# Two attentions' openings rearranged: which engine copies, splits and loads, and one more mask written by ScalarE

### What is the reference?

```python
def _L0_xattn_ref(query, key, value, mask, ...):
    Q = (query @ w_q.T + b_q).reshape(B, Sq, 16, 16).transpose(0, 2, 1, 3)
    K = (key @ w_k.T + b_k)...; V = (value @ w_v.T + b_v)...
    scores = jnp.einsum('bhqd,bhkd->bhqk', Q, K) / sqrt(16)
    scores = jnp.where(mask[:, None, :, :] == 0, -1e30, scores)
    return (softmax(scores) @ V, heads joined) @ w_o.T + b_o

def _L1_xattn_ref(q, encoder_k, encoder_v, encoder_attention_mask, wo_w, wo_b):
    # no projections: q, k, v are split into heads as they are
    scores = jnp.einsum('bhqd,bhkd->bhqk', qh, kh) + encoder_attention_mask
    return relu((softmax(scores) @ vh, heads joined) @ wo_w.T + wo_b)

x = x + _L0_xattn_ref(_layernorm(x), ctx, ctx, mask0, ...)
x = x + _L0_ffn_ref(_layernorm(x), ...)      # 8 experts, best 2
x = x + _L1_xattn_ref(_layernorm(x), ctx, ctx, mask1, ...)
x = x + _L1_ffn_ref(_layernorm(x), ...)      # products of values rounded to fp4
```

### Which lines change?

The layer norms run in three parts (blocks 0-1, 2-3, 4-7) in place of four quarters. The turned x of the first attention is copied to SBUF by ScalarE instead of VectorE. The first keys are split by GpSimd instead of VectorE, before anything else that it does with data; its mask conversions move behind block 1, its split of the context behind all blocks. The loads of the opening are issued by ScalarE (x, the weights of the query and the key inputs stay in SyncE's queue), the stores by SyncE. The second part of block n - 1 is written after the normalisation of block n + 2 and before the copy of block n + 1. All 24 units of the maxima of block 0 stand among blocks 4 to 7 (5, 6, 6 and 7 units) instead of 12; they are cut and turned before the six units of block 1. In the bodies, the mask of one more score unit of every five is written by ScalarE: j = 2 in the first attention, j = 0 in the second.

```diff
+LN_PARTS = [slice(0, QUARTER), slice(QUARTER, 2 * QUARTER), slice(2 * QUARTER, NT)]
...
-        c = slice(q * QUARTER, (q + 1) * QUARTER)
+        c = LN_PARTS[q]
...
@@ make_queries
-        e.wait_ge(measured, (q + 1) * QUARTER)
-        ln_vector(e, q)
+
+    def norms(e, i):
+        e.wait_ge(measured, LN_PARTS[i].stop)
+        ln_vector(e, i)
 
     def normalise(e, n):
-        e.wait_ge(norm_ready, n // 2 + 1)
+        e.wait_ge(norm_ready, min(n // 2, 2) + 1)
...
         for c in range(KC):
-            e.tensor_copy(xnT[:, n % 2, c, :], tp[n % 2][:, c, :]).then_inc(xnT_ready, 1)
+            e.activation(xnT[:, n % 2, c, :], tp[n % 2][:, c, :], ACT.Copy).then_inc(xnT_ready, 1)
...
@@ attention
-    FILLED = [u for u, (_, j) in enumerate(UNITS2) if j == -1 or (exact_mask and j == 2)]
+    FILLED = [u for u, (_, j) in enumerate(UNITS2) if j in ((-1, 0, 2) if exact_mask else (-1, 2))]
...
-        AMONG = {n: FIRST_UNITS[3 * (n - 4):3 * (n - 3)] for n in range(4, NB)}
+        AMONG = {4: FIRST_UNITS[0:5], 5: FIRST_UNITS[5:11], 6: FIRST_UNITS[11:17], 7: FIRST_UNITS[17:24]}
...
-            return raw2[:, n % 2, :]
+            return raw2[:, n % 2, :] if exact_mask else M2[:, 0, n % 2, :]
...
@@ block.sync
             if projected:
                 q_weights(e, *projection)
-            load_mask1(0, 0)
-            e.wait_ge(rest_clear, 1)
-            load_mask2(0, 0)
-            e.dma_start(wo[:], woT.rearrange("(c p) t -> p c t", p=P)).then_inc(w_loaded, 16)
-            e.dma_start(bos[:], bo.partition_broadcast(P)).then_inc(w_loaded, 16)
             if with_keys:
                 store_values(e)
                 store_key_parts(e, 0)
-                q_store(e, 0)
-                e.wait_ge(keys_stored, 48)
-                load_keys(0)
...
-            q_store(e, 1)
-            q_wait_stored(e, 0)
-            load_first_queries(0)
-            q_store(e, 2)
-            load_mask1(1, 1)
-            load_mask2(0, 1)
-            q_store(e, 3)
-            q_wait_stored(e, 1)
-            load_first_queries(1)
-            for n in range(4, NB):
+            for n in range(NB):
                 q_store(e, n)
-            if with_keys:
-                store_key_parts(e, 1)
...
             store_max(0, 0)
+            if with_keys:
+                store_key_parts(e, 1)
...
@@ block.gpsimd
-            convert1(0, 0, 0)
-            convert2(0)
+            if with_keys:
+                split_keys(e)
             for n in range(NB):
                 q_third_part(e, n)
-                if n == 1 and with_keys:
-                    split_context(e)
+                if n == 1:
+                    convert1(0, 0, 0)
+                    convert2(0)
             spread_values(0)
             convert1(1, 0, 1)
+            if with_keys:
+                split_context(e)
@@ block.tensor
             write_banks()
+            turn_max(0, 0, 0)
             for m, v in FIRST_UNITS[AMONG_COUNT:]:
                 pass1(m, v)
-            turn_max(0, 0, 0)
@@ block.scalar
             q_normalise(e, 1)
+            load_mask1(e, 0, 0)
+            e.wait_ge(rest_clear, 1)
+            load_mask2(e, 0, 0)
+            if projected:
+                q_context(e, 0)
             for n in range(NB):
-                if n % 2 == 0 and n // 2 + 1 < 4:
-                    q_ln_scalar(e, n // 2 + 1)
+                if n == 0:
+                    q_ln_scalar(e, 1)
+                if n == 2:
+                    q_ln_scalar(e, 2)
                 if n + 2 < NB:
                     q_normalise(e, n + 2)
+                if n >= 1:
+                    q_second_part(e, n - 1)
+                if projected and n + 1 < NB:
+                    q_context(e, n + 1)
                 q_first_part(e, n)
-                q_second_part(e, n)
+                if n == 1:
+                    if with_keys:
+                        e.wait_ge(keys_stored, 48)
+                    load_keys(e, 0)
+                    e.wait_ge(v_clear, 3)
+                    if with_keys:
+                        e.wait_ge(values_stored, 16 * 2 * B)
+                    load_values(e, 0)
+                    e.dma_start(wo[:], woT.rearrange("(c p) t -> p c t", p=P)).then_inc(w_loaded, 16)
+                    e.dma_start(bos[:], bo.partition_broadcast(P)).then_inc(w_loaded, 16)
+                if n in (2, 3):
+                    q_wait_stored(e, n - 2)
+                    load_first_queries(e, n - 2)
+                if n == 5:
+                    load_mask1(e, 1, 1)
+                    load_mask2(e, 0, 1)
+            q_second_part(e, NB - 1)
@@ block.vector
             q_measure(e, 0)
-            if with_keys:
-                split_keys(e)
-            if projected:
-                q_context(e, 0)
+            q_norms(e, 0)
+            q_measure(e, 1)
+            q_norms(e, 1)
             for n in range(NB):
-                if n % 2 == 0 and n // 2 + 1 < 4:
-                    q_measure(e, n // 2 + 1)
-                if projected and n + 1 < NB:
-                    q_context(e, n + 1)
                 q_remainder(e, n)
+                if n == 0:
+                    q_measure(e, 2)
+                if n == 1:
+                    q_measure(e, 3)
+                    q_norms(e, 2)
                 for m, v in AMONG.get(n, []):
                     maxima(m, v)
+            cut_max(0, 0, 0)
             for m, v in FIRST_UNITS[AMONG_COUNT:]:
                 maxima(m, v)
-                if (m, v) == (0, NU1 - 1):
-                    cut_max(0, 0, 0)
```

More of the change, by code:

```diff
@@ L172, with layer_norm_parts @@
 QUARTER = NT // 4
-def layer_norm_quarters(nc, sb, sem, stats):
+LN_PARTS = [slice(0, QUARTER), slice(QUARTER, 2 * QUARTER), slice(2 * QUARTER, NT)]
+def layer_norm_parts(nc, sb, sem, stats):
     total, gap, spread, var, sd, inv = (sb(n, [P, NT]) for n in ("ln_total", "ln_gap", "ln_spread", "ln_var", "ln_sd",
@@ L347, in make_queries @@
     src = [PS[:, 2:4], PS[:, 4:6]] if projected else tp
-    rstd, shift, norm_ready, ln_vector, ln_scalar = layer_norm_quarters(nc, sb, sem, stats)
+    rstd, shift, norm_ready, ln_vector, ln_scalar = layer_norm_parts(nc, sb, sem, stats)
     x_loaded = [sem(f"x_loaded{q}") for q in range(4)]
@@ L449, in third_part @@
                         ALU.subtract).then_inc(part2, 1)
-    return load_weights, store, wait_stored, measure, normalise, turn, context, project, first_part, remainder, second_part, \
+    return load_weights, store, wait_stored, measure, norms, normalise, turn, context, project, first_part, remainder, second_part, \
         third_part, ln_scalar, x_loaded, xnT_ready, rest_ready
@@ L500, in attention @@
         projected, with_keys = projection is not None, key_inputs is not None
-        (q_weights, q_store, q_wait_stored, q_measure, q_normalise, q_turn, q_context, q_project, q_first_part,
+        (q_weights, q_store, q_wait_stored, q_measure, q_norms, q_normalise, q_turn, q_context, q_project, q_first_part,
          q_remainder, q_second_part, q_third_part, q_ln_scalar, x_loaded, q_turned, q_rest) = make_queries(
@@ L541, in attention @@
         FIRST_UNITS = [(0, v) for v in range(NU1)] + [(1, v) for v in range(LEAD)]
-        AMONG = {n: FIRST_UNITS[3 * (n - 4):3 * (n - 3)] for n in range(4, NB)}
+        AMONG = {4: FIRST_UNITS[0:5], 5: FIRST_UNITS[5:11], 6: FIRST_UNITS[11:17], 7: FIRST_UNITS[17:24]}
+        assert AMONG[NB - 1][-1] == (0, NU1 - 1)
         AMONG_COUNT = sum(len(units) for units in AMONG.values())
@@ L566, in wait_bank, with load_first_queries, load_queries, load_mask1 @@
                 e.wait_ge(exp_done, G - 2)
+        def load_first_queries(e, n):
+            for r, (qi, _) in enumerate(PAIRS):
+                e.dma_start(QS[r * DK:(r + 1) * DK, n, :, :],
+                            query_parts[qi].rearrange("(h d) t -> d h t", d=DK)[:, :, bass.ts(n, BLK)]
+                            ).then_inc(q_first[n], 16)
+        def load_queries(e, n, k, g):
+            for r, (qi, _) in enumerate(PAIRS):
+                e.dma_start(QS[r * DK:(r + 1) * DK, k, 4 * g:4 * g + 4, :],
+                            query_parts[qi].rearrange("(h d) t -> d h t", d=DK)[:, 4 * g:4 * g + 4,
+                                                                                bass.ts(n, BLK)]
+                            ).then_inc(q_loaded[k][g], 16)
+        def load_mask1(e, n, k):
+            e.dma_start(raw1[:, k, :, :], mask[bass.ts(n, TPB)].rearrange("t p s -> p t s")
+                        ).then_inc(raw1_loaded[k], 16)
+        def load_mask2(e, b, k):
+            e.dma_start(raw2[:, k, :], maskT[b, 0:KM, k * BLK:(k + 1) * BLK]).then_inc(raw2_loaded[k], 16)
+            for j in range(4):
+                e.dma_start(raw2r[32 * j:32 * j + KR, k, :], maskT[b, KM:SK, k * BLK:(k + 1) * BLK]
+                            ).then_inc(raw2_loaded[k], 16)
+        def load_keys(e, b):
+            for r, (_, kj) in enumerate(PAIRS):
```

(17 more changed lines are left out.)

### What does the profiler show before the change?

One profiled execution on the slowest core, in us unless ns is written; L12 is line 12 of the kernel. 1 busy time (PEld: TensorE's weight loads), 2 busy tenths in 40 slices (PEclk: granted clock), 3 DMA queues, 4 the chain that ended last, 5 costly groups with the idle time before them and its releaser, 6 DMA issues. The chain is left out here.

```text
span 1511.5 us, 26830 instructions
## 1 busy us (share of the span) xinstructions
PE 1272.8 (84%) x7317; PEld 930.8 (62%) x7345; DVE 1010.0 (67%) x3853; ACT 679.1 (45%) x1243; POOL 521.4 (34%) x541
## 2 busy tenths in 40 slices
PE   4656899996833999999999823699999959999997
PEld 2323455554832888888888712355555448999996
DVE  4657688853487455555555444778887269999996
ACT  1433677774204333323332234377777744444442
POOL 3322345431033445544544432213343312332331
PEclk8786999998566999999999955599999979999999
DMA  6876353301652233333333279333341000000000
GB/s 208 139 149 192 93 124 97 84 18 36 241 177 68 44 51 49 49 52 51 49 49 53 41 189 204 80 78 96 89 102 47 2 1 11 18 16 17 18 19 18
DMA packets 123150, 117.82 MB, mean 78 GB/s; under 512 B 25476, under 2 KB 112428, under 8 KB 123052
## 3 DMA queue, kind: packets, MB, share of 16 engines
q1 hardware_dynamic: 109228, 97.76, 25.2%
q0 software_dynamic: 13824, 18.88, 7.7%
HBM read 78.42 MB, written 37.39 MB: 77 GB/s over the span
## 5 line engine op out<-in xcount | busy, mean ns | idle before, releaser
L1051 DVE CUSTOM_DVE_ANT_0 a_PS<-a_PS,a_raw 128x154 f32<-128x154 f32 x1024 | 293.1, 350 | 84.6 <-PE a_PS L790 78.4
L1018 ACT ACTIVATE a_E<-a_PS 128x512 f32<-128x512 f32 x320 | 189.6, 595 | 69.5 <-PE a_PS L829 42.8
L790 PEld LDWEIGHTS a_PS<-a_K,a_QS 96*128 96x128 bf16 x1024 | 84.2, 103 | 168.0 <-DVE a_rmax L1051 88.6
L790 PE MATMUL a_PS<-a_K,a_QS 96*128 96x154 bf16 x1024 | 143.2, 248 | 44.4 <-DVE a_rmax L1051 39.3
L1644 POOL DMA_INDIRECT acc_dram<-e_y,e_row_out x72 | 113.9, 1583 | 168.4 <-DVE e_y L1778 159.9
L1051 DVE DVE_READ_ACCUMULATOR2_ANT a_rmax<- 128x1 f32 x1024 | 145.7, 142 | 0.0
L1706 PE MATMUL e_yp<-m_W,e_hidT 128*128 x576 | 136.4, 380 | 0.8 <-ACT e_hidT L1741 0.8
L1706 PEld LDWEIGHTS e_yp<-m_W,e_hidT 128*128 128x128 f32 x576 | 103.8, 190 | 12.3 <-issue 1.0
L1687 PE MATMUL e_h<-e_W1high,e_xgT 128*128 x288 | 109.5, 421 | 1.0 <-DVE e_xgT L1764 1.0
L1687 PE MATMUL e_h<-e_W2high,e_xgT 128*128 x288 | 102.5, 396 | 6.8 <-DVE e_W2low L1758 6.8
L829 PE MATMUL a_PS<-a_QS,a_K 99*128 99x512 bf16 x256 | 101.1, 395 | 2.3 <-issue 1.0
(11 more groups left out here) (269 smaller groups left out, 2945.1 us busy)
## 6 DMA issues: line engine op xcount, KB each, us to landing
a_QS<-query_parts SPq DMA_DIRECT2D x288, 64.0 KB, 2.4
query_parts<-a_parts SPq DMA_DIRECT2D x16, 768.0 KB, 4.8
a_QS<-query_parts SPq DMA_DIRECT2D x24, 256.0 KB, 11.2
a_raw<-in_mask SPq DMA_DIRECT2D x16, 308.0 KB, 4.0
X<-in_x SPq DMA_DIRECT2D x4, 1024.0 KB, 11.6
W<-in_w1T SPq DMA_DIRECT2D x8, 512.0 KB, 7.8
xn_dram<-r_xn SPq DMA_DIRECT2D x8, 512.0 KB, 3.1
m_W<-in_w2T SPq DMA_DIRECT2D x8, 512.0 KB, 9.9
```

The lines of the kernel that those rows point to most:

```text
L790: mm = e.matmul(S1[:, v % 2, i * SK:(i + 1) * SK], QS[0:ROWS, k, h, t * P:(t + 1) * P], K[0:ROWS, b % 2, h, :], start=(i == 0), stop=True, ...
L1018: e.activation(E[:, g % 2, j + 1, :], S2[:, G % 3, :], ACT.Exp).then_inc(exp_done, 1)
L1051: mx = e.tensor_tensor_reduce(s, s, M1[:, k, t, :], 1.0, -3e38, ALU.add, ALU.max, rmax[:, k, t, h:h + 1])
```

### How long did it take before?

| | us |
|---|---|
| median of 3 runs | 1515.19 (1512.01 to 1522.41) |
| profiled execution | 1513.33 |
| its span | 1511.5 |
| opening and body of the first attention | 0 to 132, 132 to about 335 |
| opening and body of the second attention | 870 to 972, 972 to about 1205 |
| busy in the span: PE, VectorE, ScalarE, GpSimd | 1272.8, 1010.0, 679.1, 521.4 |

### Did it help?

The edit hardly moved the run time (-0.39%).

Over 20 runs each the changed kernel took 1508.8 us (1500.94 to 1513.11) and the kernel before 1513.0 us (1508.19 to 1522.41). The ratio is 0.9961, with a 95% interval of 0.9949 to 0.9973: 0.4% faster by the ratio, which is some 6 us (the two medians lie 4 us apart), where 1488 us and a gain of 27 us were forecast. The forecast's range, 1470 to 1508 us, does not hold the median.

What follows compares the result with a forecast made beforehand. The wait chain was taken to set the openings, with no engine full; in the bodies PE was busy 29.77 and 29.93 of 30 us. Sum: 1515 - 2 - 10 - 5 - 10 = 1488 us, range 1470 to 1508.

Steps and rivals of the forecast that it cites:

- The masks: Both attention bodies: 32 and 64 mask matmuls leave PE, ScalarE gets 32 copies in each; 5 and 10 us faster.
- the discount for the rotating banks: Bodies: three banks rotate and copies delay the next scores, so 7 and 15 us of PE are taken as 5 and 10.
- The first opening: 0 to 132 us: gains less ScalarE's added copies (10 us), load issues and longer PE rounds, netted to -2 us.
- The norms in three parts: Openings: earlier norms, with GpSimd's later context split, remove most of PE's 11 us wait for x normalised.
- The step that failed in the second opening: 870 to 972 us: loads in another queue should remove ScalarE's store wait, within a forecast net of -10 us.
- the store wait: Openings: ScalarE stands 9.69 us for a query store sharing a queue with waiting query loads; another queue should remove it.
- The other gain forecast there: Of 18 units of maxima after the last block, 12 go among the blocks and six are hidden behind the cut.
- The price of the loads in ScalarE's queue: Openings: ScalarE issues 37 loads at 0.66 us each, costing 15 to 25 us an opening.
- wait for the maxima: Openings, after the last block: 18 units of maxima run, 13.84 us in ScalarE's wait for the turned maxima.

### Why was the prediction wrong?

The forecast was 1488 us, 27 us less than before: 15 from the masks of the two bodies, 12 from the openings. By the ratio of 0.9961 some 6 us were measured. Two misses of about 10 us each make the difference. The second opening gained 0.1 us instead of 10. The first body grew by 4.9 us instead of shrinking by 5, because PE stood 9.7 us longer for late queries. What gain is left comes from the masks: with them alone put back, the kernel is 0.6% slower than before. What was right and what was not:

**The masks, forecast -5 and -10 us: right in size.** PE was busy 29.8 of 30 us in the bodies and ScalarE had 8 of 30 free, so 32 and 64 matmuls were traded for 32 copies of 0.60 us in each body. With the masks alone put back the bodies grew by 5.3 and 9.5 us and the kernel took 1523.66 us, 1.0063 of before against 0.9961. That is 0.15 to 0.17 us net for each matmul, against 0.22 to 0.25 us of PE estimated before the discount for the rotating banks. Whether the rest is that discount or a cheaper matmul is not shown; the sum came out either way.

**The first opening, forecast -2 us: right in size, by luck.** It went from 133.1 to 131.0 us as the sum of two larger changes: the eight blocks of tokens took 7.5 us longer, and the tail of maxima behind them took 9.6 us less. The norms in three parts did help, as forecast: PE's waits for x normalised fell from 19.2 to 7.7 us. But its waits for the copies of the turned x, now ScalarE's, rose from 2.0 to 9.6 us, and ScalarE stood 9.3 us for a store where it had stood for none.

**Left out of the forecast, and the main cause of the gain lost in the first attention: the late split of the context.** Its parts are not needed until the second attention, and the prediction counted the move only as a relief for the norms. But SyncE's queue waits for those parts to be stored before it issues the 4 MB of expert weights, and behind the weights stand the queries of block 2. The weights left at 139.2 instead of 130.9 us, and PE stood 14.4 us for the queries instead of 4.7. With only the split and the store of its parts put earlier, that wait fell to 5.5 us, the first body from 239.7 to 230.3 us, and the kernel to 1500.65 us, 0.9903 of before. By the ratios that is some 9 of the missing 21 us.

**The step that failed in the second opening, forecast -10 us, measured -0.1: the store wait and its cause.** The prediction said that ScalarE stood 9.69 us for a store "because the stores share a queue with the waiting query loads", and that with the loads in another queue this wait should go. The shared queue was not the cause. In the kernel before, that store was issued 0.02 us after its last part was cut, and it then took 13.6 us to land among query loads that had already been issued. In the changed kernel, with the loads in ScalarE's queue, ScalarE's waits for stores rose from 11.1 to 19.0 us: the store of block 1 was issued 0.02 us after its parts were ready, at 920.11 us, behind query loads issued from 915.00 us on, and landed 12.3 us later. The DMA engines moved 102 to 128 GB/s while the queries were loaded and 380 to 391 GB/s for the stores once the loads were through. The change also made this store ready later, by cutting the second of a block's three parts behind a later normalisation: it was ready 35.0 us after the opening began, against 28.4 us before. With that order alone put back, the waits for stores fell to 6.6 us.

The other gain forecast there came. With all maxima of block 0 among the blocks, the tail of the opening, from the last cut of a block to the end, shrank by 9.3 us. The blocks grew by 9.2 us and used it up. With half of the units put back behind the blocks, the blocks were 4.4 us shorter with the same waits for stores, so that much is the price of the units among them. What made up the other 4.8 us is not shown; the waits for stores, 7.9 us longer in total, are a likely part of it.

It is not shown that the store waits set the opening's length. With the second part cut earlier, 12.4 us of these waits went, and the second opening was 1.5 us longer (1515.68 us, 0.9998 of before), with 10 us more of ScalarE standing among its DMA issues. When the second query load came three blocks later, the wait moved from block 5 to block 7 and the opening stayed at 94.9 us. Both fit a fixed amount of transfer that the blocks pay for in one place or another, and both fit a chain of engines in which the waits are partly slack. An opening with one of the loads left out would tell; there is no such run, so this stays open.

**The price of the loads in ScalarE's queue, forecast at 15 to 25 us an opening, was far too high in the changed kernel.** The issues ran beside ScalarE's work, as rows with overlapping times show: `ACTq L588` starts at 31.05 us, within a normalisation that runs from 31.02 us for 0.60 us. ScalarE's own idle time put down to issues was 1.9 us in the second opening. It depends on the order of the work: with the second part cut earlier it was 11.8 us. This error hid the one on the store wait. Added up in full, the terms named for the second opening (9.7 us of store wait, 13.8 us of wait for the maxima, 15 to 25 us of issues) give -8.5 to +1.5 us and not -10; had the issues been priced at 1.9 us, the same terms would have given -22 us.

**The unchanged stages, forecast 0, differ by 5.2 and 1.8 us in the two profiles.** The experts' stage, with 5.2 us, is taken up below. These are profiles of one execution each; how much of the measured ratio they are is not settled.

### What carries over to other kernels?

When work that nobody needs soon is moved to the end, look for what its result gates: a queue that waits in order holds everything behind it, here 4 MB of weights and then the queries that the busiest engine was about to need. Before a transfer is given a queue of its own, compare the time at which its data were ready with the time at which it was issued: here they lay 0.02 us apart, and the delay was in the transfer itself. And a wait that vanishes in an experiment is a gain only if the stretch gets shorter.

### What did the runs show of the hardware?

The experts' stage, the same code in all kernels, took 509.3 to 515.5 us. Its length went with the time that PE was busy for the same 2198 matmuls. The whole stage in the kernel before and in the changed one:

```profile
367.84:877.16 509.32, 437.73 (x2198) 371.44 (x2198) 284.35 (x939) 149.82 (x270) 206.53 (x174) 0.90 0.34 75
```

```profile
370.64:885.11 514.47, 441.21 (x2198) 374.87 (x2198) 284.24 (x939) 149.83 (x270) 206.56 (x174) 0.89 0.34 74
```

So 3.5 of the 5.2 us are PE's busy time. Over all eight profiles it ran from 437.3 us (a stage of 509.3 us) to 442.9 us (515.5 us). Much of it is the granted clock of TensorE in the first 20 us. The windows of the kernel before, of the changed one, and of the one with the query load three blocks later:

```profile
367.84:387.84 20.00, 14.48 (x83) 14.18 (x84) 10.45 (x53) 13.74 (x26) 0.00 (x0) 0.59 0.41 142
```

```profile
370.64:390.64 20.00, 14.48 (x69) 14.17 (x69) 8.49 (x38) 12.04 (x23) 0.00 (x0) 0.51 0.42 145
```

```profile
371.49:391.49 20.00, 14.48 (x98) 14.14 (x99) 12.05 (x63) 14.32 (x28) 0.00 (x0) 0.67 0.46 160
```

PE is busy 14.48 us in each, but gets 83, 69 and 98 matmuls done: at 0.51 nearly all the stretch is at 1.2 GHz, at 0.67 a third of it is at 2.4. The three profiles at 0.50 or 0.51 besides the changed kernel's have the stage at 513.9 to 515.5 us, those at 0.59 to 0.67 at 509.3 to 512.5. It is not the whole of it, as 0.59 and 0.67 both came with 509.3 us. In the kernel before, PE had stood idle for 8.67 us when its work in this stage began. So some 3 us of a difference between two profiles can be the clock's in one short stretch, and a gain of 0.4% is not to be read from one pair. The Trainium skill, "TensorE: Matmul & The Clock Gate", Part 1, says that the number of slow matmuls at a start varies from run to run. The runs fit that in so far as the mean granted clock of one kernel varied: over the 20 runs of the changed kernel it was 0.890 to 0.900, with the longest run (1513.11 us) at 0.890 and the shortest (1500.94 us) at 0.900. The median was 0.895 there and 0.900 over 18 runs of the kernel before; whether the change itself costs some of the clock is not settled.

The view of the DMA engines in the second opening shows them busy nine tenths or more both at 102 to 128 GB/s and at 380 to 391 GB/s. A busy share near 1 says that they are taken, and not that much is moved.
